# Two residual depthwise convolutions with group norm: cheaper group sums on TensorE, and normalisation on two engines

## The diff under test

- The host sets row 56 of each half of X to ones, adds a column to W0, and loads a small array MARKS with the averaging matrices. W0's 57th output column is the sum over its 56 outputs (VectorE, `sum_w0`), so the layer-0 matmul, now 57 wide, also puts the column sum of its result into row 56 of X.
- The mean of layer 1 comes from that row: two DMAs bring it to 24 partitions (`move_gain`), VectorE reduces it (`sum_gain`), and one matmul per half adds it to the mean of layer 0. ScalarE therefore takes only squares for layer 1, of all 16 images. Layer 0's statistics go from 9 to 7 images on ScalarE and from 7 to 9 on VectorE.
- The sums of layer 0 take 8 matmuls instead of 16, those of layer 1 take 6 instead of 16, and the halves alternate.
- Images 14 and 15 of both normalisations move from GpSimd to ScalarE, which gets a shift (-mean x scale) from GpSimd.
- The constant rows are built in two parts, and the order on each engine is new.

```diff
-ACT_IMAGES = (9, 8)
+STAT_IMAGES = (7, NB)
+POOL_IMAGES = 14
...
+            def move_gain(u):
+                sp.wait_ge(x1_done, ADDS * (u + 1))
+                if u >= 1:
+                    sp.wait_ge(gain_summed, u)
+                for s in range(2):
+                    row = s * SIDE + ONE
+                    sp.dma_start(GAIN[s * CG:(s + 1) * CG].rearrange("c b v -> c (b v)"),
+                                 X[u % NX][row:row + 1].rearrange("p c b v -> p c (b v)")).then_inc(gain_moved, 16)
...
+                    if p == GAIN_PART and exists(u + 2):
+                        move_gain(u + 2)
...
+            def sum_gain(u):
+                dve.wait_ge(gain_moved, 32 * (u + 1))
...
+                nc.vector.tensor_reduce(out=GAINS[u % 3][0:2 * CG], in_=GAIN[:], axis=mybir.AxisListType.X, op=ALU.add
+                                        ).then_inc(gain_summed, 1)
+
+            def sum_w0(g):
+                dve.wait_ge(rows_placed[g % 2], 64 * (g // 2 + 1))
+                nc.vector.tensor_reduce(out=W0[g % 2][:, :, ONE], in_=W0[g % 2][:, :, 0:H], axis=mybir.AxisListType.X,
+                                        op=ALU.add).then_inc(w0_summed, 1)
...
-                    if i in (0, 1, 3) and exists(v - 1):
-                        statistics(1, v - 1, (0, 1, 3).index(i))
                     if i == 0 and exists(v + 1):
+                        statistics(v + 1, 2)
+                    if i == 3 and exists(v - 1):
+                        sum_gain(v - 1)
+                    if i == 7 and rows_group(v - 1) is not None:
+                        sum_w0(rows_group(v - 1))
+                    if i == 3 and exists(v + 1):
                         variance(0, v + 1)
-                    if i == 2 and exists(v + 1):
+                    if i == 4 and exists(v + 1):
                         scale(0, v + 1)
-                    if i in (4, 5, 6) and exists(v + 2):
-                        statistics(0, v + 2, i - 4)
-                    if i == 6 and exists(v - 1):
+                    if i == 6 and exists(v + 2):
+                        statistics(v + 2, 0)
+                    if i == 8 and exists(v + 2):
+                        statistics(v + 2, 1)
+                    if i == 9 and exists(v - 1):
                         variance(1, v - 1)
-                    if i == 8 and exists(v - 1):
+                    if i == 10 and exists(v - 1):
                         scale(1, v - 1)
...
+                if l == 0:
+                    pe.wait_ge(squares_done, u + 1)
+                    for s in range(2):
+                        nc.tensor.matmul(total0[WIDE[s]], AVG[PART[s]], ST0[u % 2][PART[s], :, 0], start=True, stop=False)
+                    for s in range(2):
+                        nc.tensor.matmul(total0[WIDE[s], STAT_IMAGES[0]:], AVG[PART[s]],
+                                         ST0[u % 2][PART[s], STAT_IMAGES[0]:, 1], start=False, stop=False
+                                         ).then_inc(sums_begun[s], 1)
+                else:
+                    pe.wait_ge(gain_summed, u + 1)
+                    nc.tensor.matmul(means[1][WIDE[0]], GAIN_AVG[PART[0]], GAINS[u % 3][:], start=True, stop=True)
+                    for s in range(2):
+                        nc.tensor.matmul(total1[WIDE[s], :, 0], AVG[PART[s]], ST1[u % 2][PART[s]], start=True, stop=False
+                                         ).then_inc(sums_begun[s], 1)
...
-                    if i == 0 and exists(v + 1):
+                    if i == 3 and exists(v + 1):
                         begin_sums(0, v + 1)
-                    if i == 7 and exists(v - 1):
+                    if i == 11 and rows_group(v) is not None:
+                        constant_rows(rows_group(v), 0)
+                    if i == 0 and rows_group(v - 1) is not None:
+                        constant_rows(rows_group(v - 1), 1)
+                    if i == 9 and exists(v - 1):
                         begin_sums(1, v - 1)
...
+            def normalise(l, u):
+                act.wait_ge(shift_ready[l], u + 1)
+                for b in range(POOL_IMAGES, NB):
+                    last = nc.scalar.activation(normalised(l, u)[:, :, b, :], X[u % NX][:, :, b, :], ACT.Identity,
+                                                bias=SHIFT[l][u % 2][:, b - POOL_IMAGES:b - POOL_IMAGES + 1],
+                                                scale=SCALE[l][u % 2][:, b:b + 1])
+                last.then_inc(xn_act[l], 1)
...
             for v in PHASES:
+                if exists(v - 2):
+                    normalise(1, v - 2)
+                if rows_group(v - 1) is not None:
+                    copy_rows(rows_group(v - 1))
...
                 if exists(v - 1):
-                    statistics(1, v - 1, range(4, 6))
-                    squares(1, v - 1)
...
+                    statistics(1, v - 1, range(0, 4))
+                if exists(v + 1):
+                    squares(v + 1)
                 if exists(v - 1):
-                    statistics(1, v - 1, range(6, 8))
+                    statistics(1, v - 1, range(4, 8))
+                if exists(v + 1):
+                    mean(0, v + 1)
+                if exists(v - 1):
+                    statistics(1, v - 1, range(8, 12))
+                if exists(v + 1):
+                    deviation(0, v + 1)
+                if exists(v - 1):
+                    statistics(1, v - 1, range(12, 16))
                 if exists(v + 2):
-                    statistics(0, v + 2, range(2, 4))
+                    statistics(0, v + 2, range(0, 5))
                 if exists(v - 1):
                     mean(1, v - 1)
-                if exists(v + 2):
-                    statistics(0, v + 2, range(4, 7))
+                if exists(v + 1):
+                    normalise(0, v + 1)
                 if exists(v - 1):
                     deviation(1, v - 1)
...
             for v in PHASES:
-                if exists(v - 2):
-                    normalise(1, v - 2)
                 if exists(v + 1):
                     normalise(0, v + 1)
+                if exists(v - 1):
+                    normalise(1, v - 1)
```

More of the change, by code:

```diff
@@ L28 @@
 LAG = 30
+GAIN_PART = 2
 RELOAD_LAG = 2
-ACT_IMAGES = (9, 8)
-CONST = 64
+STAT_IMAGES = (7, NB)
+POOL_IMAGES = 14
 ADDS = 8
+ONE = H
+OUT = H + 1
+MEAN1 = 3 * NB
+CONST = 5 * NB
+ROWS_END = CONST + PAIRS * OUT
 F32 = mybir.dt.float32
@@ L63, in residual_convs @@
         SCALE = [[sb(f"SCALE{l}_{k}", [128, NB]) for k in range(2)] for l in range(2)]
-        AVG = sb("AVG", [128, H])
-        TINY = sb("TINY", [128, 1])
+        SHIFT = [[sb(f"SHIFT{l}_{k}", [128, NB - POOL_IMAGES]) for k in range(2)] for l in range(2)]
+        MARKS = sb("MARKS", [128, 2 * OUT + 1])
+        AVG, GAIN_AVG = (MARKS[:, k * OUT:(k + 1) * OUT] for k in range(2))
+        TINY = MARKS[:, 2 * OUT:]
         SKIP = sb("SKIP", [128, 4, CG, V], mybir.dt.bfloat16)
@@ L70, in residual_convs @@
         sums = ps("sums", [128, BANK])
-        total = sums[:, 0:2 * NB].rearrange("p (b s) -> p b s", s=2)
+        total0 = sums[:, 0:MEAN1].rearrange("p (b s) -> p b s", s=3)
+        total1 = sums[:, MEAN1:CONST].rearrange("p (s b) -> p b s", s=2)
+        means = (total0[:, :, 1], total1[:, :, 1])
         x_loaded = [sem(f"x_loaded{k}") for k in range(NX)]
@@ L76, in residual_convs @@
         w1_loaded = [sem(f"w1_loaded{k}") for k in range(2)]
-        pe_loaded = sem("pe_loaded")
+        marks_loaded = sem("marks_loaded")
         psum_cleared = sem("psum_cleared")
         st_cleared = sem("st_cleared")
-        avg_filled = sem("avg_filled")
+        gains_filled = sem("gains_filled")
         act_images = sem("act_images")
-        dve_stats = [sem(f"dve_stats{l}") for l in range(2)]
-        squares_done = [sem(f"squares{l}_done") for l in range(2)]
+        dve_stats = sem("dve_stats")
+        squares_done = sem("squares_done")
+        gain_moved = sem("gain_moved")
+        gain_summed = sem("gain_summed")
         sums_begun = [sem(f"sums_begun{s}") for s in range(2)]
@@ L91, in residual_convs @@
         scale_ready = [sem(f"scale{l}_ready") for l in range(2)]
-        xn_ready = [sem(f"xn{l}_ready") for l in range(2)]
+        shift_ready = [sem(f"shift{l}_ready") for l in range(2)]
+        xn_pool = [sem(f"xn{l}_pool") for l in range(2)]
+        xn_act = [sem(f"xn{l}_act") for l in range(2)]
+        rows_begun = [sem(f"rows_begun{s}") for s in range(2)]
         rows_done = [sem(f"rows_done{s}") for s in range(2)]
         rows_copied = sem("rows_copied")
+        w0_summed = sem("w0_summed")
         rows_placed = [sem(f"rows_placed{k}") for k in range(2)]
@@ L109, in exists, with rows_group @@
             return 0 <= u < UNITS
-        def has_rows(v):
-            return v % 2 == 1 and 0 <= (v + 1) // 2 < NGROUP
+        def rows_group(v):
+            return v // 2 + 1 if v % 2 == 0 and 0 <= v // 2 + 1 < NGROUP else None
         sums_order = [(l, u) for v in PHASES for l, u in
```

(148 more changed lines are left out.)

146 lines of the change are left out of this document (82 added, 64 removed).

## What the kernel has to compute

```python
def gn(v, G=32, eps=1e-5):                    # over (12 channels, H, W) of each image
    g = v.reshape(B, G, C // G, H, W)
    m = mean(g, axis=(2, 3, 4)); s = var(g, axis=(2, 3, 4))
    return ((g - m) / sqrt(s + eps)).reshape(v.shape)

# x: (32, 384, 56, 56) float32
# layer 0: circular depthwise convolution along H with 56 taps, after a position term pe (C, H)
y = gn(x) + pe
x = x + depthwise(concat([y, y[:, :, :55]], axis=2), weight[C, 1, 56, 1]) + bias
# layer 1: depthwise 3 x 3, padding 1
x = x + depthwise(gn(x), k[C, 1, 3, 3], padding=1)
```

## Baseline

| what | value |
|---|---|
| time, median of 3 runs | 1469.94 us (1469.39 to 1472.06) |
| profiled execution | 1470.78 us, span 1469.0 us, granted clock 0.996 |
| PE busy | 1417.3 us (96%), 17152 matmul records |
| DVE busy | 1228.6 us (84%) |
| ACT busy | 1134.5 us (77%) |
| POOL busy | 1234.4 us (84%) |
| DMA | 399.80 MB, mean 272 GB/s |
| matmul lines, records | 292, 301, 313, 284 (convolutions): 3072 each; 328, 331, 340, 343 (sums): 1024 each |
| normalisation on POOL, L496 | x2048, 621 ns each |
| statistics on DVE, L214 | x960, 424.4 us busy |

### One profiled run, no edit

One profiled execution on the slowest core, in us unless ns is written; L12 is line 12 of the kernel. 1 busy time (PEld: TensorE's weight loads), 2 busy tenths in 40 slices (PEclk: granted clock), 3 DMA queues, 4 the chain that ended last, 5 costly groups with the idle time before them and its releaser, 6 DMA issues.

```text
span 1469.0 us, 46542 instructions
## 1 busy us (share of the span) xinstructions
PE 1417.3 (96%) x17152; PEld 972.9 (66%) x17152; DVE 1228.6 (84%) x2118; ACT 1134.5 (77%) x5026; POOL 1234.4 (84%) x2058
## 2 busy tenths in 40 slices
PE   1789999999999999999999999999999999999998
PEld 1356666766666766666776666676666677666665
DVE  2588898898888888889889888888888988988873
ACT  5688888787888788788878888878878887888640
POOL 2589889888988988988988998898898898899852
PEclk9899999999999999999999999999999999999999
DMA  9438878888888888888888888888888788888433
GB/s 376 157 110 296 281 277 283 297 290 292 284 275 288 291 286 300 290 277 283 283 289 294 300 292 272 285 287 289 299 291 278 281 284 295 289 299 292 164 141 151
DMA packets 124277, 399.80 MB, mean 272 GB/s; under 512 B 17424, under 2 KB 17552, under 8 KB 124048
## 3 DMA queue, kind: packets, MB, share of 16 engines
q1 hardware_dynamic: 123792, 396.81, 77.4%
q10 hardware_dynamic: 256, 0.01, 0.0%
HBM read 220.43 MB, written 176.16 MB: 270 GB/s over the span
## 4 chain that ended last, share of the span: by engine, by line
PE 94%; ACT 2%; POOL 1%; DVE 1%; DMA 1%; issue 0%; ACTq 0%; SPq 0%; DVEq 0%
PE conv L292 29%; PE conv L301 20%; PE conv L313 17%; PE conv L284 17%; PE sums L328 3%; PE sums L340 3%; PE sums L353 2%; PE sums L331 2%; POOL XN L496 1%; PE sums L343 1%; ACT SKIP L404 1%; ACT SKIP L405 1%; DMA X<-x 1%; ACTq L442 0%; DVE X L235 0%
## 5 line engine op out<-in xcount | busy, mean ns | idle before, releaser
L496 POOL TENSOR_SCALAR XN<-X,NEG,SCALE 128x336 f32<-128x336 f32 x2048 | 1233.5, 621 | 207.9 <-PE conv L301 146.4
L292 PE MATMUL conv<-XN,W 64*56 64x448 f32 x3072 | 818.3, 541 | 0.0
L301 PE MATMUL conv<-XN,W 64*56 64x432 f32 x3072 | 774.9, 528 | 0.0
L313 PE MATMUL conv<-XN,W 64*56 64x448 f32 x3072 | 745.7, 544 | 5.0 <-DVE X L235 5.0
L284 PE MATMUL conv<-XN,W 64*56 64x448 f32 x3072 | 725.8, 544 | 2.1 <-POOL XN L496 1.8
L404 ACT ACTIVATE SKIP<-X 128x336 bf16<-128x336 f32 x1088 | 513.4, 472 | 164.5 <-DVE X L235 116.0
L244 DVE TENSOR_TENSOR X<-conv,X 128x896 f32<-128x896 f32 x384 | 416.2, 1084 | 162.3 <-PE conv L301 161.9
L405 ACT ACTIVATE SKIP<-X 128x336 bf16<-128x336 f32 x1088 | 511.4, 470 | 0.0
L235 DVE TENSOR_TENSOR X<-conv,X 128x896 f32<-128x896 f32 (+1 forms) x512 | 428.9, 849 | 14.6 <-PE conv L313 14.4
L214 DVE BATCH_NORM_STATS2 ST<-X 128x6 f32<-128x336 f32 x960 | 424.4, 494 | 5.7 <-DMA X<-x 5.6
L292 PEld LDWEIGHTS conv<-XN,W 64*56 64x56 f32 x3072 | 309.0, 126 | 92.1 <-issue 6.0
(11 more groups left out here) (26 smaller groups left out, 480.2 us busy)
## 6 DMA issues: line engine op xcount, KB each, us to landing
X<-x SPq DMA_DIRECT2D x384, 448.0 KB, 4.9
out<-X SPq DMA_DIRECT2D x384, 448.0 KB, 3.5
W<-w SPq DMA_DIRECT2D x32, 1008.0 KB, 7.1
W<-w SPq DMA_DIRECT2D x32, 336.0 KB, 4.7
W<-ROWS SPq DMA_DIRECT2D x120, 1.3 KB, 2.8
PE<-pe SPq DMA_DIRECT2D x1, 220.0 KB, 7.2
W<-ROWS ACTq DMA_DIRECT2D x8, 1.3 KB, 3.4
```

The source lines that it names most:

```text
L292: nc.tensor.matmul(conv1[q // 2 % 2][TILES[s][1], q % 2, 0:N], W1[u // 2 % 2][TILES[1 - s][0], c, 2 - 2 * s, :], normalised(1, u)[TILES[1 ...
L301: nc.tensor.matmul(bank[:, :, 1 - s:V - s], W1[u // 2 % 2][TILES[1 - s][0], c, 2 * s, :], normalised(1, u)[TILES[1 - s][0], c, :, s:V - 1 ...
L313: nc.tensor.matmul(conv0[cols, n % 3, 0:N], W0[u // 2 % 2][rows, c, :], normalised(0, u)[rows, c].rearrange("p b v -> p (b v)"), start=Tru ...
L496: last = nc.gpsimd.tensor_scalar(normalised(l, u)[:, :, b, :], X[u % NX][:, :, b, :], NEG[l][u % 2][:, b:b + 1], SCALE[l][u % 2][:, b:b + ...
```

## Timing with the edit

The edit saved 6.8% of the run time.

The changed kernel takes 1369.84 us (1369.07 to 1372.31); the ratio to the kernel before is 0.932, interval 0.930 to 0.934.

The account below looks back on a forecast made before the run. TensorE was taken to bound the kernel: 1470 us, less 85 for 36 fewer short matmuls a unit, plus 5 for waits and a longer start, gives 1390 us, 8 times in 10 between 1372 and 1425.

Parts of the forecast that it names:

- fewer short matmuls for the group sums on TensorE: Sums on TensorE: 28 records a unit instead of 64, 36 fewer, saving 1.33 us a unit, 85 us in all.
- The price of a record: Short matmuls of sums on TensorE: 0.037 us each, from gaps of 0.60 and 0.58 us for 16 records between convolutions.
- The step that failed: Constant rows on TensorE: they keep 12 matmuls a group, so no saving was counted for them.
- The waits: Other engines waiting in order for each other's results, plus a longer start: 5 us taken off the gain.
- VectorE waiting for the gain: VectorE, waiting for the DMA-moved gain, falls 1.5 us or more a unit behind PE's new pace: 1475 us; slower given 0.05.
- None of its lines waits: TensorE in the steady part: busy all of 45.6 us, none of its matmul lines waiting for anything worth counting.
- The slack of the others: VectorE 16.4, GpSimd 17.4, ScalarE 17.1 us a unit, all under PE's 19.5; slack of 2 to 3 us, called thin.
- 2.19 units in a window of 45.6 us: Line 292 on TensorE: 105 matmul records at 48 a unit between 700 and 745.6 us, so 20.8 us a unit.

## Review

### Why the prediction was right in its main cause and wrong on the constant rows and the waits

A unit is 12 steps of one channel each; a step with no short matmul and no wait lasts 1.477 us, before and after. What a part costs is told below as the time of its steps over that, in us a unit; there are 64 units.

**The main cause is the one forecast: fewer short matmuls for the group sums on TensorE, 28 records a unit in place of 64.** The steps with sums cost 2.67 us a unit before and 1.17 after, 96 us over 64 units, where the whole gain was 99.8. With the changed kernel's new wait removed, 64 records in rows of eight put back cost 81.5 us (1326.7 to 1408.2 us). How much of this reaches the total depends on the other engines: in the old kernel the same cut to 28 records, with nothing else changed, gave 40.5 us only.

**The price of a record held.** The prediction took 0.037 us from the gap between two convolutions around a burst, and got 85 us for 36 records. Cutting the old kernel from 64 to 28 records (half of the partial sums were left out, the order kept) took 1.35 us a unit off its steps with sums, 0.0375 each, 86 us. The other 10 of the 96 us go with the order, which the prediction gave no price: 28 records cost 1.32 us a unit in rows and 1.17 with the two halves alternating. With all 64 records kept and only their order alternated, the sums went from 2.67 to 2.20 us and the old kernel from 1469.5 to 1444.3 us. The Trainium skill, TensorEngine Tiling (Array Packing), section Key Properties, says that different tiles can execute weight loads and matmuls in parallel. This trace agrees: the alternation alone gave 25 us.

**The step that failed: the constant rows were put at nothing.** These are 12 short matmuls for every two units, and the prediction took them as unchanged because their number is. They went from 0.96 to 0.29 us a unit, 43 us in all; without that the time would have come out inside the range (an estimate, 1370 + 43 = 1413 us). Before, one step every second unit lasted 3.4 us: it held 24 records, 12 in one quadrant and then 12 in another, and a wait of 0.64 us for VectorE's addition. Alternating the halves alone, the wait left as it was, brought the step to 2.9 us and gave 13 us (1456.6 us). With VectorE's six bn_stats left out, the rows not alternated, the wait was gone and the step lasted 2.92 us, about 16 us in all. If the two add up, 12 to 14 us are left for the spreading over two steps; that was not run by itself.

**The waits were priced at 5 us and were 38.** The prediction said that the other engines stay under TensorE's pace by busy time, took 5 us off for waits and a longer start, and named VectorE waiting for the gain as the way in which it could fail. That wait came, at 0.6 us a unit and not the 1.5 that would have undone the gain. In every second unit SyncE first waits for ScalarE's copy of the constant rows, issues four DMAs for them (2.86 us), and then the two of the gain (1.52 us); VectorE stands at the reduction for about 2.3 us, and TensorE's step lasts 2.7 to 3.9 us instead of 1.48. With the reduction two steps later, nothing else changed, the kernel takes 1326.7 us: the change gives 43 us of its gain back there.

**That the total is off by 20 us only is luck.** Against the prediction the steps show 11 us more on the sums, 43 more on the rows and 33 less through the waits; they nearly cancel.

**"None of its lines waits" was read from the wrong quantity.** Before the change too, 0.37 us a unit were lost in steps without sums or rows, most of it to a wait for VectorE's addition, and more in the step with rows. It showed on PE as busy time, as long as any quadrant still worked. The Trainium skill, Perfetto Trace Analysis, section Identifying the Most-Contended Engine, says that matmul busy time is not a good measure of how close TensorE is to roofline. The traces agree that it is not: PE was busy 649.41 of 650 us before, and 649.45 in the old kernel with 28 records of sums, which did a unit in 20.99 us instead of 21.70.

**The slack of the others was read too large.** The prediction counted 2.19 units in a window of 45.6 us, 20.8 us each; over whole steps a unit took 21.70. Its busy times a unit came out low with it: in the changed kernel VectorE was busy 17.5 us a unit and ScalarE 18.3 (567.14 and 591.68 of 650 us, at 20.12 us a unit), where 16.4 and 17.1 were forecast.

**The work moved off VectorE and GpSimd was needed, which the prediction had only as slack.** With the sums cut to 28 records in the old kernel and nothing else, the sums fell by 86 us, but the lost time in other steps rose from 0.37 to 1.03 us a unit, for VectorE's additions and in one step for GpSimd's normalisation, and the kernel took 1429.0 us. With six of VectorE's bn_stats left out as well it was 1403.1 us, and then TensorE's longest waits were for GpSimd, which normalised all 16 images and was busy 93% of the time (606.56 of 650 us). What remains to the 1326.7 us of the changed kernel with the later reduction, 76 us, is the rows, the alternation of the sums, GpSimd's two images, and the new order on each engine. How it divides was not measured.

### What to carry to other kernels

The gap around a burst of short matmuls gave the right price for removing some of them here (0.037 us forecast, 0.0375 measured). But look at every such burst, also at those whose count stays: the order in which they go to the quadrants, and what else waits in their step, was worth as much as half of the forecast gain. Compare the length of whole steps of the loop; in a kernel that works in quadrants, busy time hides waits. When the bounding engine is made faster by 7%, look at once for the in-order engines behind it: here the waits for VectorE and GpSimd took back half of the 86 us that fewer sums gave, as long as their own work stayed. And see whether a reduction that waits for a small DMA stands ahead of work that the bounding engine waits for: here two steps later gave 43 us.

### What the runs showed of the hardware that was not expected

- A small DMA was not cheap to issue. Placing a constant row (1.3 KB) took SyncE 675 ns, moving a gain row (21 KB) 740 ns, and storing a part of X (448 KB, 128 partitions) 343 ns. One partition as the source is not the whole reason, as loading W0 (348 KB, 128 partitions) took 672 ns (medians of the changed kernel; one row of its issues as the profile has it):

```profile
L186 SPq DMA_DIRECT2D W<-ROWS x120: 654/675/871, 90.8 to 1261.5; - x120
```

- The same 16 records of sums, in alternating quadrants, cost little in one step and much in another of the changed kernel: in every second unit the step lasted 1.77 us against 1.48 without them, 0.018 us a record, and in the others 2.24 us. In the kernel before, a step with some 30 records in rows lasted 2.7 to 3.0 us in the mean. Why the two kinds of steps with 16 records differ was not tried.
